# A four-layer graph network on one core: norm rows to ScalarE, edge counts by streaming, and SP begins all window loads of layers 0 and 2

## Chip, cores, metric

One NeuronCore of a Trainium2 chip runs the whole program. The metric is device time in microseconds (us), the median over a few executions. The engines are named as in the profile: PE (TensorE), DVE (VectorE), ACT (ScalarE), POOL (GpSimd) and SP (the sync engine, which only begins transfers); SPq and ACTq are the queues in which these engines issue, and PEld is the weight load of PE.

## The reference, cut to what matters

There are 100,000 nodes with 64 features, 50,000 edges sorted by their target, and four layers. All are pre-norm with a residual:

```python
h = maximum(layernorm(x), 0); x = x + L0(h)   # gcn with self loops, expmap0, proj
h = maximum(layernorm(x), 0); x = x + L1(h)   # relu(h[src] + attr@We + be), sum, MLP, leaky, layernorm
h = maximum(layernorm(x), 0); x = x + L2(h)   # mean over edges of h[src], linear
h = maximum(layernorm(x), 0); x = x + L3(h)   # relation attention, two linears
# L0: deg = segment_sum(ones, dst) + 1; out = sum over edges and the node itself of
#     (h@W)[src] * deg[src]**-.5 * deg[dst]**-.5, + b
```

So each layer begins from the rows `h`, which the stage before it writes to memory, and the number of edges of each node is needed from layer 0 on.

## The kernel before, in words

The nodes lie in 28 blocks of 3,584 (128 partitions x 28 rows of 64, tiles of 128x1792 f32, 0.9 MB), the edges in 28 tiles of 128x14. A stage is a loop over the 28 blocks. The stages in order are: a setup (tables, sort test, first edge of each window), `norm0` (first layer norm, edge counts), layer 0, layer 1, layer 2, the attention logits, layer 3.

**Order of work.** Every engine has an instruction stream of its own and runs it strictly in order. `rotate(engine, parts)` writes it: in step i it calls each part for block i minus the part's lag, in the order of the list. The first four or eight and the last steps are written out, the steps between are a hardware loop with four blocks in its body. Parts of different engines meet only in semaphores (`wait_ge`, `then_inc`). `layer(...)` chooses between two programs by a flag; with these inputs the `together` programs run.

**A layer's step.** POOL gathers the source rows of an edge tile from `h_even` or `h_odd` (L875). SP writes them to `messages_d` in edge order (`keep_edges`, L741). Each window of 128 nodes then needs its 128 edge rows from the place where its edges begin: `windows` (L751, L759) reads four edge numbers into registers, waits until the one-hot that last used the buffer is used, and begins four loads of 32 KB; seven such groups make a block. In layer 1 SP begins all seven; in layers 0, 2 and 3 SP begins groups 0, 2, 4, 6 (`SP_GROUPS`) and ACT groups 1, 3, 5 (`window_loads`, L1585). DVE writes a one-hot of the edges' targets for each group (L2161, three buffers in turn), PE multiplies rows by one-hot to sum them per node (`sums`, L1198), ACT copies the sums out (`z_turns`, L1529), PE multiplies by the weights, DVE scales, adds the bias, adds to X and makes the next norm.

**SP's step in a layer** is, in order: `keep_edges` (lag 1), `rows_of` (lag 2: waits until the stores of the same slot, four blocks back, have landed, then loads X and in layers 0, 1, 3 H), `windows` (lag 2: waits until the edge tile after it is stored), `store` (lag 3 + `last`: waits for `block_done`, then stores X and H). In layers 0 and 1 `last` is 2, in layers 2 and 3 it is 1.

**The norm.** DVE sums each row (`totals`), subtracts the mean in two halves into C[s % 2] (`centers`, L2210; L1868 in norm0), ACT squares the halves into H (L1418), DVE sums these (L1878), ACT takes the root (L1422; L1432 in norm0), DVE the reciprocal (L1886), and `relu_scaled` (L1890) writes `max(C, 0) * scale` to H, the next layer's rows; `block_done` follows.

**Norm0's counts.** For each of the seven one-hots (L1929) PE does four matmuls with the one-hot as weights and a column of ones as the moving operand (`counts`, L1061), one column of PSUM each; `take_counts` (L1936) copies 28 columns to `rdeg`. After norm0, and before layer 0's first index tile, DVE makes `dinv = 1 / sqrt(rdeg + 1)` and `1 / max(rdeg, 1)` (L1969 to L1978), with the root on ACT between.

Of the kernel before, what the change touches and what calls it, by code (L numbers as in the profile page):

```python
# [13 lines left out]
P = 128  # L14
N, E, D, ED, R = 100000, 50000, 64, 32, 16
NI = 28
# [16 lines left out]
GW4 = 4  # L33
# [101 lines left out]
def gnn_kernel(nc, x, src, dst, eattr, etype, W0, b0, We, be, W1, b1, W2, b2, eps_gin, gamma, beta,  # L135
# [4 lines left out]
    with ctx:  # L140
# [78 lines left out]
        iota = sb("iota", [P, P])  # L219
        ident_eps = nF[:, 0:P]  # L220
# [87 lines left out]
        COUNTS = [MP[0], MP[1], OP[0], OP[1]]  # L308
# [33 lines left out]
        onehot_used = signal("onehot_used", {p: 4 * GROUPS for p in ("norm0",) + NODE})  # L342
        counts_taken = signal("counts_taken", {"norm0": 4})
# [22 lines left out]
        std_ready = signal("std_ready", LN)  # L366
        usquared = signal("usquared", {"node0": 4})
# [167 lines left out]
        def _(sp):  # L535
# [194 lines left out]
            def layer_io(n, extra, tiles):  # L730
# [12 lines left out]
                def windows(k, s, i):  # L743
# [6 lines left out]
                    for g in range(GROUPS) if n == 1 else SP_GROUPS:  # L750
# [9 lines left out]
                last = 2 if n < 2 else 1  # L760
# [63 lines left out]
        def _(pool):  # L824
# [9 lines left out]
            step(nc.gpsimd.memset(ones[:, :], 1.0))  # L834
            step(nc.gpsimd.memset(ident[:, :], 0.0))
# [180 lines left out]
        def _(pe):  # L1016
# [47 lines left out]
            layer(pe, lambda: rotate(pe, [(counts, 0, 0)]), lambda: pe.sem_inc(passed, 1))  # L1064
# [345 lines left out]
        def _(act):  # L1410
# [18 lines left out]

            def norm0_root(k, s, i):  # L1430
# [3 lines left out]
            rotate(act, [(squares_of("norm0"), 0, 0), (norm0_root, 0, 0)])  # L1434
# [198 lines left out]
            act.wait_ge(even_in, 1)  # L1633
# [40 lines left out]
        def _(dve):  # L1674
# [217 lines left out]

            def block_ready(phase, k, s, i):
# [40 lines left out]
            def take_counts(k, s, i):  # L1934
                dve.wait_ge(onehot_used.sem, onehot_used.value("norm0", k, GROUPS * (s + 1)))
                step(v.tensor_copy(nodes(rdeg, k * 4 + s), COUNTS[s][:, 0:NI]))  # L1936
                dve.sem_inc(counts_taken.sem, 1)

            def norm_center(k, s, i):
                block_ready("norm0", k, s, i)  # L1940
                center(X[s], s)
# [8 lines left out]
            def norm0(k, s, i):  # L1950
                rstd("norm0", k, s, s + 1)
                relu_scaled(s)
                dve.sem_inc(block_done.sem, 1)

            def norm_beside_products():
                beside["stats"] = False
                o = [degree_onehot(g) for g in range(GROUPS)]
                rotate(dve, [o[0], (take_counts, 1, 1), o[1], (norm_variance, 1, VARIANCE_STEPS + 2), o[2], o[3],
                             (norm_center, 0, CENTER_STEPS), o[4], o[5], (norm0, 1, 2), o[6]], step)

            def norm_with_scattered():
# [3 lines left out]
                rotate(dve, [(norm_variance, 1, VARIANCE_STEPS + 2), (norm_center, 0, CENTER_STEPS), (norm0, 1, 2)], step)  # L1965
# [471 lines left out]
```

## Time and profile before

| | us |
|---|---|
| three runs | 5053.63, 5053.82, 5061.02 (median 5053.82) |
| the profiled execution | 5059.59 |
| its span, first to last instruction | 5057.9 |
| DVE / PE / POOL / ACT busy in it | 3988.4 / 3565.8 / 1945.7 / 1131.6 |
| mean granted TensorE clock | 0.863 |

The profile is of one execution. Its times are from the span's start. Busy time is that of an engine's instructions, without waits, branches, register work and the issue of transfers; for SP, whose work is the issue, the timeline lists the time each issue took. TensorE's clock is a share of 2.4 GHz. Idle time of an engine ahead of an instruction is given in brackets with what ended it.

### The profile page before, as it was taken

How to read it: one execution, taken by the hardware profiler on the slowest of the kernel's cores; microseconds unless marked ns; L12 is line 12 of the kernel's file. 1: busy time of each engine (PE TensorE's matmuls, PEld its weight loads, DVE VectorE, ACT ScalarE, POOL GpSimd, SP SyncE). 2: the span in 40 equal slices, each digit the busy share in tenths (PEclk: the TensorE clock that was granted, in tenths of full speed). 3: DMA queues.
4: the chain of work that ended last, by engine and by line, in shares of the span. 5: the costliest groups of instructions: out<-in, count | busy, mean ns of one | idle time of the engine just before them, and what ended most of it. 6: DMA issues, size and time to landing. Idle time of an engine off the chain costs nothing.

```text
span 5057.9 us, 73673 instructions
## 1 busy us (share of the span) xinstructions
PE 3565.8 (70%) x20763; PEld 2273.2 (45%) x20763; DVE 3988.4 (79%) x4144; ACT 1131.6 (22%) x1854; POOL 1945.7 (38%) x2019
## 2 busy tenths in 40 slices
PE   0577736666646888878715555399999999577777
PEld 0577724344324555555514444233333333266666
DVE  2777838888883888878848889699999999757777
ACT  0111103232322333333311122111111111033333
POOL 1000057444207443433037775166666666100000
PEclk9999996666668999889866666699999999789999
DMA  5445458878745555545427777422222222178886
GB/s 104 96 106 111 95 119 214 200 181 202 194 131 134 164 162 157 160 143 173 136 89 210 219 211 221 139 57 57 57 59 64 57 57 67 33 199 215 214 211 168
DMA packets 1242412, 706.18 MB, mean 140 GB/s; under 512 B 1151658, under 2 KB 1156113, under 8 KB 1241893
## 3 DMA queue, kind: packets, MB, share of 16 engines
q1 hardware_dynamic: 1033428, 597.89, 43.2%
q0 software_dynamic: 63568, 72.46, 7.0%
q10 hardware_dynamic: 145152, 33.09, 3.3%
q8 instruction: 72, 1.18, 0.1%
q14 instruction: 192, 1.56, 0.1%
HBM read 432.13 MB, written 279.94 MB: 141 GB/s over the span
## 4 chain that ended last, share of the span: by engine, by line
DVE 45%; PE 19%; issue 19%; DMA 4%; SPq 4%; POOL 3%; ACT 2%; DVEq 2%; ACTq 2%; POOLq 0%
DVE C L2363 10%; PE PS L1198 5%; DVE H L1890 3%; POOL GR L875 3%; DVE X L2195 3%; DVE A L2161 3%; DVE st L1878 3%; DVE C L2210 3%; DMA messages_d<-GR 3%; DVE PS L2204 3%; PE PS L1195 2%; DVE A L2184 2%; DVE A L2181 2%; DVE A L2223 2%; DVE A L1929 2%
## 5 line engine op out<-in xcount | busy, mean ns | idle before, releaser
L875 POOL DMA_INDIRECT GR<-h_odd,ix x1176 | 1141.9, 971 | 1087.7 <-issue 661.8
L875 POOL DMA_INDIRECT GR<-h_even,ix x784 | 775.9, 990 | 1179.2 <-DVEq L2151 712.5
L2363 DVE SCALAR_TENSOR_TENSOR C<-X,relcol,PS 128x896 f32<-128x896 f32 x896 | 962.2, 1140 | 61.0 <-PE PS L1381 29.0
L1381 PE MATMUL PS<-C,WR 128*64 128x512 f32 x3584 | 859.8, 605 | 18.7 <-DVE C L2363 17.0
L2161 DVE TENSOR_TENSOR A<-PS,local 128x512 f32<-128x512 f32 x784 | 530.7, 690 | 289.2 <-PE PS L1198 158.3
L1529 ACT ACTIVATE TT<-PS 128x512 f32<-128x512 f32 x448 | 243.9, 544 | 1314.3 <-PE PS L1198 1178.7
L1198 PE MATMUL PS<-A 128*64 128x128 f32 x3136 | 357.4, 341 | 226.2 <-DVE A L2161 118.2
L1198 PE MATMUL PS<-A,WIN 128*64 128x128 f32 x3136 | 361.6, 343 | 143.7 <-DVE A L2161 119.8
L1381 PEld LDWEIGHTS PS<-C,WR 128*64 128x64 f32 x3584 | 213.2, 135 | 539.2 <-DVE C L2363 393.7
L1061 PE MATMUL PS<-ones,A 128*128 128x1 f32 x1568 | 352.0, 353 | 136.0 <-DVE A L1929 132.5
L1061 PEld LDWEIGHTS PS<-ones,A 128*128 128x128 f32 x1568 | 342.7, 330 | 145.5 <-DVE A L1929 141.8
L1193 PE MATMUL PS<-ident,H 128*128 128x128 f32 x392 | 160.4, 409 | 334.7 <-DVE A L2161 198.7
L1198 PEld LDWEIGHTS PS<-A 128*64 128x64 f32 x3136 | 194.8, 162 | 328.6 <-DVE A L2161 102.5
L1878 DVE TENSOR_REDUCE st<-H 128x14 f32<-128x896 f32 x280 | 290.3, 1078 | 27.0 <-ACT H L1418 18.6
L1198 PEld LDWEIGHTS PS<-A,WIN 128*64 128x64 f32 x3136 | 196.2, 163 | 247.5 <-issue 115.6
L1418 ACT ACTIVATE H<-C 128x896 f32<-128x896 f32 x280 | 257.1, 945 | 223.9 <-DVEq L1870 126.8
L1195 PE MATMUL PS<-nF,H 128*128 128x128 f32 x784 | 197.6, 336 | 133.5 <-DVE A L2161 108.7
L1193 PEld LDWEIGHTS PS<-ident,H 128*128 128x128 f32 x392 | 67.5, 172 | 426.1 <-issue 241.5
L1195 PEld LDWEIGHTS PS<-nF,H 128*128 128x128 f32 x784 | 128.7, 202 | 248.2 <-DVE A L2161 133.5
L2195 DVE TENSOR_TENSOR X<-X,A 128x1792 f32<-128x1792 f32 x112 | 226.1, 2019 | 1.1
L1649 ACT ACTIVATE A<-GR 128x896 f32<-128x896 f32 x112 | 102.7, 943 | 463.3 <-DMA GR<-h_odd,ix 463.3
L1929 DVE TENSOR_TENSOR A<-iota,local 128x512 f32<-128x512 f32 x196 | 130.4, 690 | 90.5 <-PE PS L1061 58.4
(265 smaller groups left out, 5547.7 us busy)
## 6 DMA issues: line engine op xcount, KB each, us to landing
x_stream<-X SPq DMA_DIRECT2D x84, 896.0 KB, 3.8
X<-x_stream SPq DMA_DIRECT2D x84, 896.0 KB
h_even<-H SPq DMA_DIRECT2D x56, 896.0 KB, 5.3
messages_d<-GR SPq DMA_DIRECT2D x112, 448.0 KB, 5.5
h_odd<-H SPq DMA_DIRECT2D x56, 896.0 KB, 5.6
H<-h_odd SPq DMA_DIRECT2D x56, 896.0 KB
X<-in_x SPq DMA_DIRECT2D x54, 896.0 KB
A<-messages_d SPq DMA_DIRECT2D x1064, 32.0 KB
```

What stands on the lines that cost most here:

```text
L875: pool.indirect_dma_start(G[s][:, j * D:(j + 1) * D], None, SOURCE[phase], bass.IndirectOffsetOnAxis(ap=ix[s][:, j:j + 1], axis=0)).then_i ...
L1061: ins = nc.tensor.matmul(COUNTS[s][:, at:at + 1], ONEHOT[ONCE[g]][:, t * P:(t + 1) * P], ones[:, 0:1], start=True, stop=True)
L1195: nc.tensor.matmul(to, H[s][:, lo:lo + P], ident_eps[:, 0:P], start=True, stop=False)
L1198: ins = nc.tensor.matmul(to[w * D:(w + 1) * D, :], WIN[s % 2][:, (g * GW4 + t) * D:(g * GW4 + t + 1) * D], ONEHOT[ONCE[g]][:, t * P:(t + 1 ...
L1381: ins = nc.tensor.matmul(to[half * D:(half + 1) * D, :], weights, mask[:, lo:lo + SPLIT], start=r == 0, stop=r == RP - 1 + side)
L1418: nc.scalar.activation(half_of(H[s], half), half_of(C[s % 2], half), ACT.Square).then_inc(squared.sem, 1)
L1529: nc.scalar.activation(TT[:, lo:lo + width], AGG[q % 2][:, 0:width], ACT.Copy).then_inc(z_turned.sem, 1)
L1878: issue(v.tensor_reduce(spread_of(s, 0)[:, lo:hi], rows(H[s])[:, lo:hi, :], AX.X, ALU.add))
L1929: v.tensor_tensor(ONEHOT[ONCE[g]].rearrange("p (t e) -> p t e", e=P), iota[:, :].unsqueeze(1).broadcast_to([P, GW4, P]), spread(at, GW4, P ...
L2161: v.tensor_tensor(ONEHOT[ONCE[g]].rearrange("p (t e) -> p t e", e=P), SIDE[:, 0:P].unsqueeze(1).broadcast_to([P, GW4, P]), spread(at, GW4, P),
L2195: step(v.tensor_tensor(X[s][:, :], X[s][:, :], hidden_rows(s)[:, :], ALU.add))
L2363: v.scalar_tensor_tensor(out=to, in0=kinds, scalar=relcol[:, r:r + 1], in1=(TPS, TPD)[side][:, 0:CW], op0=ALU.is_equal, op1=ALU.mult).then ...
```

## The change

Five things are done.

1. **Window loads.** In layers 0 and 2 SP begins all seven groups (as in layer 1 before); ACT's `window_loads` leave these layers. `last` becomes 2 in layer 2.
2. **Norm rows.** In norm0 and in the `together` programs of layers 0, 1 and 2, `relu_scaled` leaves DVE. DVE gives the reciprocal with a semaphore and without waiting for its end (`scale_given`); ACT writes H with one Relu activation for each of the 28 rows of a partition, 128x64, the row's scale as a [128,1] operand (`normed_rows`, four quarters of seven); the last one signals `block_done`. DVE waits ahead of a block's centers until the block two before, which used the same C, is done (`rows_normed`).
3. **Edge counts.** Each one-hot of norm0 is now the moving operand, 512 columns, of one matmul whose weights are 128 columns of zeros but for one column of ones; seven accumulate in one bank (`COUNT_ROWS`), a row of counts for each group. ACT copies the bank (`counts_keep`), PE turns it with four transposes (`counts_turn`), DVE takes the counts from there. POOL has two more memsets in the setup.
4. **Order in norm0.** One-hots 0, 1, 2, then centers, counts, variance, one-hots 3, 4, reciprocal, one-hots 5, 6; ACT's root and rows have lag 1.
5. **Node factors.** They are made inside layer 0, at its second index tile.

```diff
-                    for g in range(GROUPS) if n == 1 else SP_GROUPS:
+                    for g in range(GROUPS) if n < 3 else SP_GROUPS:
...
-                last = 2 if n < 2 else 1
+                last = 2 if n < 3 else 1
...
-            def counts(k, s, i):
-                if i is None or i >= SLOTS:
-                    pe.wait_ge(counts_taken.sem, counts_taken.value("norm0", k, s - 3))
-                for g in range(GROUPS):
+            def counts(g):
+
+                def part(k, s, i):
                     pe.wait_ge(onehot_ready.sem, onehot_ready.value("norm0", k, GROUPS * s + g + 1))
-                    for t in range(GW4):
-                        at = g * GW4 + t
-                        ins = nc.tensor.matmul(COUNTS[s][:, at:at + 1], ONEHOT[ONCE[g]][:, t * P:(t + 1) * P], ones[:, 0:1], start=True, stop=True)
-                    ins.then_inc(onehot_used.sem, 1)
+                    nc.tensor.matmul(COUNT_ROWS[s % 2], one_column[:, GROUPS - g:GROUPS - g + P], ONEHOT[ONCE[g]],
+                                     start=g == 0, stop=g == GROUPS - 1).then_inc(onehot_used.sem, 1)
+                return part, 0, 0
+
+            def counts_turn(k, s, i):
+                pe.wait_ge(counts_kept.sem, counts_kept.value("norm0", k, s + 1))
+                if i is None or i >= 2:
+                    pe.wait_ge(counts_taken.sem, counts_taken.value("norm0", k, s - 1))
+                for t in range(GW4):
+                    ins = nc.tensor.transpose(COUNTS[s % 2][:, t * P:(t + 1) * P], count_rows[s % 2][:, t * P:(t + 1) * P], ident[:, :])
+                ins.then_inc(counts_turned.sem, 1)
+
+            def count_rounds():
+                c = [counts(g) for g in range(GROUPS)]
+                rotate(pe, [c[0], c[1], (counts_turn, 1, 0), *c[2:]])
...
+            def normed_rows(phase, quarter):
+                per = NI // 4
+
+                def part(k, s, i):
+                    act.wait_ge(scale_ready.sem, scale_ready.value(phase, k, s + 1))
+                    for node in range(quarter * per, (quarter + 1) * per):
+                        ins = nc.scalar.activation(H[s][:, node * D:(node + 1) * D], C[s % 2][:, node * D:(node + 1) * D], ACT.Relu,
+                                                   scale=spread_of(s, 0)[:, node:node + 1])
+                    if quarter == 3:
+                        ins.then_inc(block_done.sem, 1)
+                return part
...
+            def counts_keep(k, s, i):
+                act.wait_ge(onehot_used.sem, onehot_used.value("norm0", k, GROUPS * (s + 1)))
+                nc.scalar.activation(count_rows[s % 2], COUNT_ROWS[s % 2][:, :], ACT.Copy).then_inc(counts_kept.sem, 1)
+
+            def norm0_parts(counting):
+                n4 = [(normed_rows("norm0", q), 1, 0) for q in range(4)]
+                return [(squares_of("norm0"), 0, 0), (norm0_root, 1, 0), n4[0], n4[1], *counting, n4[2], n4[3]]
...
-                    return [t[0], square, (u_squares, AHEAD + 1, 0), root, t[1], (lengths, AHEAD + 1, 0), first, t[2], second,
-                            t[3], third]
+                    n4 = [(normed_rows("node0", q), AHEAD + 2, 0) for q in range(4)]
+                    return [t[0], square, (u_squares, AHEAD + 1, 0), root, t[1], (lengths, AHEAD + 1, 0), n4[0], n4[1], t[2], n4[2], t[3], n4[3]]
...
-                    return [(attribute_tiles, 0, 0), t[0], h[0], root2, t[1], r[0], square, h[1], root, t[2], r[1], h[2], t[3], r[2],
-                            h[3], r[3], square2, (message_tiles, 0, 0)]
+                    n4 = [(normed_rows("node1", q), AHEAD + 2, 0) for q in range(4)]
+                    return [(attribute_tiles, 0, 0), t[0], h[0], root2, t[1], r[0], square, n4[0], h[1], root, n4[1], t[2], r[1], h[2], n4[2],
+                            t[3], r[2], h[3], r[3], n4[3], square2, (message_tiles, 0, 0)]
...
-                    return [t[0], first, t[1], square, second, t[2], root, third, t[3]]
+                    n4 = [(normed_rows("node2", q), AHEAD + 2, 0) for q in range(4)]
+                    return [t[0], n4[0], t[1], n4[1], n4[2], square, t[2], n4[3], root, t[3]]
...
+            def scale_given(phase, k, s, nth):
+
+                dve.wait_ge(std_ready.sem, std_ready.value(phase, k, nth))
+                v.reciprocal(spread_of(s, 0), spread_of(s, 1)).then_inc(scale_ready.sem, 1)
+
+            def rows_normed(phase, k, s, i):
+
+                if i is None or i >= 2:
+                    dve.wait_ge(block_done.sem, block_done.value(phase, k, s - 1))
...
-                rotate(dve, [o[0], (take_counts, 1, 1), o[1], (norm_variance, 1, VARIANCE_STEPS + 2), o[2], o[3],
-                             (norm_center, 0, CENTER_STEPS), o[4], o[5], (norm0, 1, 2), o[6]], step)
+                rotate(dve, [o[0], o[1], o[2], (norm_center, 0, CENTER_STEPS), (take_counts, 1, 1), (norm_variance, 1, VARIANCE_STEPS + 2),
+                             o[3], o[4], (norm0, 1, 0), o[5], o[6]], step)
...
+                    if n == 0 and i == 1:
+                        node_factors()
...
-                    return [o[0], x_sum, o[1], x_center, scaled(0), o[2], var, o[3], (lengths, late, 2), o[4], give, o[5],
+                    return [o[0], x_sum, o[1], x_center, scaled(0), o[2], var, o[3], (lengths, late, 2), give, o[4], o[5],
                             (shortened, late, 4), o[6]]
```

## Rows read from the trace of the kernel before

**Rows 1.** Busy time by stage, core 0: norm0, layer 0, layer 2.
```profile
150.00:648.00 498.00, 352.02 (x1568) 342.71 (x1568) 378.03 (x478) 62.00 (x86) 0.00 (x0) 1.00 0.48 105
648.00:1510.00 862.00, 509.35 (x2744) 316.68 (x2744) 681.28 (x654) 247.06 (x337) 377.66 (x392) 0.70 0.72 179
...
2590.00:3252.00 662.00, 339.79 (x2352) 266.58 (x2352) 536.40 (x510) 119.75 (x196) 398.25 (x392) 0.66 0.66 194
```

**Rows 2.** Instructions of line L1890 in norm0: duration min/median/max, first and last start.
```profile
L1890 DVE SCALAR_TENSOR_TENSOR H<-C,st x28: 2024/2024/2027, 185.8 to 639.5; 128x1792 f32<-128x1792 f32 x28
```

**Rows 3.** Groups of instructions: ACT squares, and roots with and without a bias column.
```profile
L1418 ACT ACTIVATE H<-C 128x896 f32<-128x896 f32 x280 | 257.1, 945 | 223.9 <-DVEq L1870 126.8 <-DVEq L2212 75.3 <-issue 21.8
...
L1422 ACT ACTIVATE st<-st,lneps 128x28 f32<-128x28 f32 x112 | 34.8, 311 | 14.2 <-DVEq L1879 13.9
...
L1432 ACT ACTIVATE st<-st 128x28 f32<-128x28 f32 x28 | 6.3, 226 | 283.4 <-DVEq L1948 283.4
```

**Rows 4.** Timeline of SP in layer 2: start us, us, what.
```profile
2918.43 0.35 SPq L689 DMA_DIRECT2D x_stream<-X  x1
...
2919.98 0.40 SPq L741 DMA_DIRECT2D messages_d<-GR  x1
...
2928.21 9.63 SPq L759 DMA_DIRECT2D A<-messages_d  x16
2940.56 0.36 SPq L689 DMA_DIRECT2D x_stream<-X  x1
```

**Rows 5.** Timeline of SP in layer 1, the last two across a loop end.
```profile
1923.90 17.78 SPq L759 DMA_DIRECT2D WIN<-messages_d  x28
...
2011.38 0.38 SPq L689 DMA_DIRECT2D h_even<-H  x1
2018.39 0.41 SPq L721 DMA_DIRECT2D GB<-edge_attr_d  x1
```

**Rows 6.** Timeline of SP in layer 0.
```profile
1108.52 0.35 SPq L689 DMA_DIRECT2D x_stream<-X  x1
...
1114.69 0.41 SPq L656 DMA_DIRECT2D X<-in_x  x1
...
1119.70 9.68 SPq L759 DMA_DIRECT2D A<-messages_d  x16
```

**Rows 7.** Timeline of SP: first and last of 28 window starts, layers 0 and 2.
```profile
706.25 9.57 SPq L759 DMA_DIRECT2D A<-messages_d  x16
...
1423.98 9.46 SPq L759 DMA_DIRECT2D WIN<-messages_d  x16
...
2636.30 9.10 SPq L759 DMA_DIRECT2D A<-messages_d  x16
...
3194.41 10.93 SPq L759 DMA_DIRECT2D WIN<-messages_d  x16
```

**Rows 8.** Timeline of ACT in layer 2: a group of window loads.
```profile
2915.76 1.87 ACTq L1585 DMA_DIRECT2D WIN<-messages_d  x4
```

**Rows 9.** Timeline of DVE in norm0: second one-hot of two steps, idle in brackets.
```profile
414.48 0.69 DVE L1929 TENSOR_TENSOR A<-iota,local 128x512 f32<-128x512 f32 x1 [2.09 <-PE PS L1061]
...
431.77 0.69 DVE L1929 TENSOR_TENSOR A<-iota,local 128x512 f32<-128x512 f32 x1 [2.08 <-PE PS L1061]
```

**Rows 10.** PE: 512-column matmuls of layer 1 by form; window products of layer 2, timeline.
```profile
L1231 PE MATMUL PS<-TT,bd 128*128 128x512 f32 x168 | 96.8, 659 | 0.0
...
2913.09 0.66 PE L1198 MATMUL PS<-A 128*64 128x128 f32 x8 [1.92 <-DVE A L2161]
...
2926.18 1.12 PE L1198 MATMUL PS<-A,WIN 128*64 128x128 f32 x8 [4.44 <-DVE A L2161]
```

**Rows 11.** Timeline of ACT and DVE in layer 1.
```profile
1963.90 1.78 ACT L1418 ACTIVATE H<-C 128x896 f32<-128x896 f32 x2
...
1964.88 2.08 DVE L1878 TENSOR_REDUCE st<-H 128x14 f32<-128x896 f32 x2 [0.49 <-ACT H L1418]
```

**Rows 12.** Timeline of POOL: the first gather of layer 0.
```profile
663.25 0.97 POOL L875 DMA_INDIRECT GR<-h_even,ix  x1 [520.89 <-DVEq L2151]
```

More of the change, by code:

```diff
@@ L219, in gnn_kernel @@
         iota = sb("iota", [P, P])
+        one_column = sb("one_column", [P, P + GROUPS])
         ident_eps = nF[:, 0:P]
@@ L305, in gnn_kernel @@
         OP = [PS[:, 1024 + 512 * i:1536 + 512 * i] for i in range(4)]
-        COUNTS = [MP[0], MP[1], OP[0], OP[1]]
+        COUNTS = [MP[0], MP[1]]
+        COUNT_ROWS = [OP[0], OP[1]]
+        count_rows = [TT[:, 512 * i:512 * (i + 1)] for i in range(2)]
         TURN_BANKS = {"edge0": MP, "edge1": TP, "edge2": MP, "edge3": MP}
@@ L342, in gnn_kernel @@
         onehot_used = signal("onehot_used", {p: 4 * GROUPS for p in ("norm0",) + NODE})
+        counts_kept = signal("counts_kept", {"norm0": 4})
+        counts_turned = signal("counts_turned", {"norm0": 4})
         counts_taken = signal("counts_taken", {"norm0": 4})
@@ L366, in gnn_kernel @@
         std_ready = signal("std_ready", LN)
+        scale_ready = signal("scale_ready", {p: 4 for p in LN})
         usquared = signal("usquared", {"node0": 4})
@@ L834, in _ @@
             step(nc.gpsimd.memset(ones[:, :], 1.0))
+            step(nc.gpsimd.memset(one_column[:, :], 0.0))
+            step(nc.gpsimd.memset(one_column[:, GROUPS:GROUPS + 1], 1.0))
             step(nc.gpsimd.memset(ident[:, :], 0.0))
@@ L1432, in norm0_root @@
                 nc.scalar.activation(st[:, 8 + 2 * (s % 2) + 1, :], st[:, 8 + 2 * (s % 2), :], ACT.Sqrt).then_inc(std_ready.sem, 1)
-            rotate(act, [(squares_of("norm0"), 0, 0), (norm0_root, 0, 0)])
+            def counts_keep(k, s, i):
[4 more added lines that the diff above has]
+                return [(squares_of("norm0"), 0, 0), (norm0_root, 1, 0), n4[0], n4[1], *counting, n4[2], n4[3]]
+            act.wait_ge(even_in, 1)
+            layer(act, lambda: rotate(act, norm0_parts([(counts_keep, 0, 0)])), lambda: rotate(act, norm0_parts([])))
             act.wait_ge(sqrt_in, 1)
@@ L1631, in act_layer @@
                 layer(act, together, apart)
-            act.wait_ge(even_in, 1)
             act_layer(0)
@@ L1934, in take_counts @@
             def take_counts(k, s, i):
-                dve.wait_ge(onehot_used.sem, onehot_used.value("norm0", k, GROUPS * (s + 1)))
-                step(v.tensor_copy(nodes(rdeg, k * 4 + s), COUNTS[s][:, 0:NI]))
+                dve.wait_ge(counts_turned.sem, counts_turned.value("norm0", k, s + 1))
+                step(v.tensor_copy(nodes(rdeg, k * 4 + s).rearrange("p (g t) -> p g t", t=GW4),
+                                   COUNTS[s % 2][:, :].rearrange("p (t g) -> p g t", t=GW4)[:, 0:GROUPS, :]))
                 dve.sem_inc(counts_taken.sem, 1)
@@ L1940, in norm_center @@
                 block_ready("norm0", k, s, i)
+                rows_normed("norm0", k, s, i)
                 center(X[s], s)
@@ L1950, in norm0 @@
             def norm0(k, s, i):
-                rstd("norm0", k, s, s + 1)
-                relu_scaled(s)
-                dve.sem_inc(block_done.sem, 1)
+                scale_given("norm0", k, s, s + 1)
             def norm_beside_products():
@@ L2111, in part @@
                         center(X[s], s)
+                    elif beside["stats"]:
+                        scale_given(phase, k, s, s + 1)
                     else:
@@ L2124, in second_give @@
             def second_give(k, s, i):
+                if beside["stats"]:
+                    scale_given("node1", k, s, 2 * s + 2)
+                    return
                 rstd("node1", k, s, 2 * s + 2)
@@ L2204, in totals, with centers @@
                 return lambda k, s, i: step(v.tensor_reduce(stat(s, 0), rows(of(s)), AX.X, ALU.add))
-            def centers(of):
+            def centers(of, node=None):
                 def part(k, s, i):
+                    if node:
+                        rows_normed(node, k, s, i)
                     for half in range(2):
@@ L2313, in apart @@
                 def apart():
+                    if n == 0:
+                        node_factors()
                     rotate(dve, look_ahead + message_part + chain_part + carry_part, step)
```

33 lines of the change are left out of this document (17 added, 16 removed).

## Prediction, made before the change was run

> **What bounds the kernel now.** I read the windows by stage first. Norm0 gives VectorE (DVE) 378 of 498 us and TensorE (PE) 352 at a granted clock of 1.00; layer 0 gives DVE 681 of 862, layer 2 DVE 536 of 662, both with TensorE's clock at 0.70 and 0.66 [rows 1]. So DVE looks like the bound, at three quarters to four fifths of each of these layers, and the instruction that the change takes from it is 2.02 us once a block [rows 2]. The second view is the timeline of SP in layer 2, and it says something else: after SP has begun a block's two stores at 2918.43 it begins the edge store, then the next rows, and the first window load only at 2928.21; sixteen window loads take 9.63 us, and at 2940.56 the next stores follow, a wait of 2.7 us later [rows 4]. SP does all of this in order, so 22.1 us hold 19.7 us of SP's own chain: DVE and SP are within 2.7 us of one another. In layer 0 the same chain is 11.2 us from the stores to the first window load [rows 6]. The third view is layer 1, where SP begins all 28 window loads already: 17.78 us, 2.54 for each group of four [rows 5].
>
> **Window loads to SP (layers 0 and 2).** ACT loses three groups of four a block, a group being 1.87 us of its queue [rows 8]; SP gains them. SP's price is read where it does just this: 17.8 us in place of 9.6 to 9.7, so +8.1 a block [rows 4, 5]. The loads themselves are the same bytes.
> Layer 2: the SP chain becomes stores, 9.8 to the first window load, 17.8, and 0.3 to the next stores: 27.9. I take 27.6, since the store lag grows by one: the rows then wait for their slot's stores to land (5.7 us in layer 0, after 0.5 us of issue [rows 6]) and no longer load against the edge store, which still has two 0.9 MB stores ahead of it. That landing, not the DVE, is what the next window load waits for. Bounds 26.4 (edge store 1.2 us sooner) and 28.2. Before, the 27 steps from window start 2636.30 to 3194.41 take 558 [rows 7]. The first three have no stores ahead of the edge store; I estimate 4.5 + 17.8 = 22.3 for each. So 24 x 27.6 + 3 x 22.3 = 729, +171. From 3194.41 to the layer's end are 58 us, because DVE is behind; it won't be then, and one block's remaining work, some 49, takes their place: -9.
> Layer 0: 11.3 + 17.8 + 0.3 = 29.4, and 24 for each of the first three, against 718 for the 27 steps from 706.25 to 1423.98 [rows 7]: 778, +60. The tail of 86 us to the layer's end becomes some 60, for the same reason: -26. Sum +34.
> Loop ends: with 28 loads a block in its body, SP in layer 1 stands still from 2011.76 to 2018.39 after the last stores of a trip [rows 5]; I expect the same gap three times in each of layers 0 and 2. Its first 6 us pass while the stores land, so I book 1.5 each: +4.5 a layer (nothing to 6.6 each).
> Layer 0 +38, layer 2 +167. Slack elsewhere doesn't help: nothing of this chain waits for DVE, ACT or PE once SP is last. The Trainium skill (DMA: Bandwidth & Descriptors, Issuing engines are not separate DMA queues) says that starting transfers from several engines saves only the sequencer's starting time, usually small beside the transfer. The rows here agree on what is saved and not on its being small. By that rule the move costs nothing, which is the first rival.
>
> **Norm rows to ACT.** DVE loses 2.02 us a block (56.7 us in each of norm0 and three layers) and a pause of 0.3. ACT gains 28 activations of 128x64 with a scale column. None is in the trace. An activation is 945 ns at 896 columns and 226 at 28, so 0.83 ns a column; a column operand adds 85 (311 against 226) [rows 3]; two halves back to back take 1.78 [rows 11], so one starts 0.835 after the other, 0.09 above its columns. That makes 0.05 + 0.09 + 0.08 = 0.22 us, 6.2 a block, 1.55 a quarter. Bounds 0.14 (column operand hidden) and 0.34 (no overlap); I take 0.22, as nothing separates these instructions. The Trainium skill (ScalarE: Activation LUTs, Rules for kernel authors) would leave a relu or a product on VectorE; 6.2 against 2.02 agrees, and by it the edit pays only where ACT is idle beside DVE.
> Layers 0 and 2: ACT has room (247 and 120 us busy [rows 1]), and what DVE gains is hidden behind SP: nothing. Block_done comes some 10 us later, but store lag 5 leaves over a step.
> Layer 1: the relu is not on the chain. DVE's next reduction waits 0.49 us for ACT's squares [rows 11], which wait for PE's first result; without the relu DVE reaches that wait 2.3 us sooner and stands there. The four products then let the next PE group start 1.2 us earlier, but the new quarter (1.55) stands ahead of ACT's second hidden quarter: +0.2 a block, and 4 us later at the layer's end: +9. Bounds -15 (0.14 each) and +35 (0.34 each, and a refetch at ACT's loop end). SP's stores move 9 us later there and use up SP's wait for the messages.
>
> **Edge counts by streaming.** 28 matmuls of one column (12.6 us a block [rows 1]) become seven of 512 columns and four transposes (0.7). A 512-column matmul is 96.8 / 84 = 1.15 us at layer 1's clock of 0.89 [rows 10]: 1.0 at 2.4 GHz, 1.7 at 1.2 GHz. In that ratio eight window products take 0.66 or 1.12; the 1.12 stands behind a pause of 4.44 us [rows 10]. DVE by itself would need 17.3 (414.48 to 431.77), less 2.3 for the relu and 2.1 for the wait on PE [rows 9]: 12.9. It won't get there, for two reasons. The fourth to seventh one-hots are written within 2.4 us at the step's end, and the next step's first one-hot needs buffer 0 back from the seventh matmul. And centers must wait for the block two before, whose rows ACT finishes only after keeping the counts. From the start of the totals to the fourth one-hot is 12.9 - 2.0 - 2.4 = 8.5; four matmuls 4.0 or 6.8; keeping the counts 0.65; the last two quarters 3.1; then the totals of the next step: 16.3 at 2.4 GHz, 19.1 at 1.2 GHz. PE stands 8 us in every step, longer than the 4.44 us, so I lean to the lower clock and take 18.5: +1.2 x 27 = +32 (-27 to +49).
>
> **The added waits and small edits.** PE's four transposes (counts_turn) wait for ACT's counts_keep, and the third to seventh count matmuls are queued behind them; ACT keeps the counts 0.65 us after the seventh matmul and PE comes to the transposes after two matmuls of the next step, 2 us, so nothing is late; without that cover it would be the difference. ACT's scale_ready wait stands ahead of counts_keep, but the scale is ready before the seventh matmul is done. In layers 0 to 2 DVE's wait for block_done ahead of centers is for a block whose rows ACT finished a step earlier: nothing, and up to 6 us if ACT fell a step behind. The reciprocal of the scale no longer waits for its own end (within the 0.3). Two POOL memsets go to the setup, where PE waits for the weights: nothing, or under 1 us. The new factor part holds DVE 13 us between the first two index tiles and the third; the gathers of those two tiles run beside it, each of 14 transfers at 0.97 us, 13.6 at the least [rows 12].
>
> **Factors moved.** They stood between norm0 and the first gather, which begins at 663.25 [rows 12], 13 us for two long reciprocals and what is around them. Now they lie beside the first gathers. What comes last instead: counts turned (+4), ACT's 6.2 for 2.0, the last store's landing of some 6 us [rows 6]: gather at about 657, -6. Cover gone, they would cost the 13 again.
>
> **Sum.** 32 - 6 + 38 + 9 + 167 = +240 on a span of 5057.9. The profiled execution took 5059.6, 1.7 around the span; the median shown is 5053.8, 5.8 below it. 5059.6 + 240 - 5.8 = 5293.8; I say 5294. A measurement here tells 0.2%, 10 us, from no change.
>
> **Rivals.** (a) SP's groups are cheap, ends faster: the 2.54 us of a group contain waiting that vanishes when ACT no longer issues beside it. The sum moves by 27 x 7 x 2 = 378 us for each us of group price (both layers), so it is nought at 1.9, ACT's own 1.87 [rows 8], and at 1.6, where DVE is again the bound, it is 240 - 355 = -115: 4939. For: ACT does a group in 1.87. Against: layer 1, where ACT issues none, has 2.54 [rows 5]. Chance 0.07; another 0.03 for a price that ends near no change. (b) TensorE stays at 2.4 GHz in norm0: 32 becomes -27, 5235. For: clock 1.00 today. Against: the 8 us pauses. 0.15. (c) Layer 1 follows DVE, -2.3 a block: 5294 - 9 - 64 = 5221. Against: the 0.49 us wait. 0.10. (d) The activations take 0.34: norm0 +1.7 more a step (+46), layer 1 +26: 5366. 0.13. Forecast 0.52.
>
> **Numbers.** (b), (c) and the forecast's bounds (layer 2 -29 to +14, layer 0 and 2 loop ends +31, norm0 -59 to +17) give 5190 at the low side, (d) and the same bounds 5385 at the high side; (a) and 0.05 beyond are left out. Slower by over 0.2%: 0.89; within: 0.03; faster: 0.08.
>
> **What would show it.** Layer 2's window loads x28 in 17.8 us and steps of 27 to 28; layer 0's of 29 to 30, with DVE idle before one-hots for want of window rows; SP never waiting for block_done there; norm0's steps of 16 to 19 with its clock below 1.00; layer 1 within 10 us of 1080; small activations every 0.22 us. I am wrong if SP's group is under 2 us or if SP waits for stores in neither layer.

## Result and the profile after

The changed kernel takes 5205.95 us (median of 4 runs, 5197.14 to 5213.78), the kernel before 5054.15 on the same chip: ratio 1.0297, 95% interval 1.0274 to 1.0319. It is 152 us slower. 5294 was forecast, 240 more than before, with a range of 5190 to 5385: the time lies in the range, 16 us above its lower end, and the forecast is 88 us too high.

The stages are measured between marks that every kernel has: SP's first edge store of layers 0, 1 and 2 (`messages_d<-GR`), POOL's first gather of the logits, the end of the span.

| us | to layer 0 | layer 0 | layer 1 | layer 2 | logits, layer 3 | span |
|---|---|---|---|---|---|---|
| before | 682.0 | 856.4 | 1076.0 | 641.8 | 1801.8 | 5057.9 |
| after | 713.7 | 885.7 | 1022.0 | 786.1 | 1803.2 | 5210.8 |
| difference | +31.7 | +29.3 | -54.0 | +144.3 | +1.4 | +152.7 |
| forecast | +26 | +38 | +9 | +167 | 0 | +240 |

The windows by stage, after (columns as in [rows 1]; norm0, layers 0, 1, 2):

```profile
150.00:697.00 547.00, 261.27 (x504) 105.45 (x504) 329.58 (x458) 268.26 (x898) 1.98 (x2) 0.76 0.44 96
697.00:1572.00 875.00, 505.43 (x2744) 302.64 (x2744) 619.80 (x625) 427.35 (x1120) 376.13 (x391) 0.64 0.66 177
1572.00:2598.00 1026.00, 804.49 (x4704) 549.71 (x4704) 778.86 (x703) 524.55 (x1400) 395.94 (x392) 0.90 0.54 157
2598.00:3403.00 805.00, 363.47 (x2352) 278.85 (x2352) 483.02 (x476) 297.91 (x980) 395.65 (x392) 0.61 0.54 160
```

Against [rows 1] DVE is less busy in every stage (layer 2: 483 us for 536) while layers 0 and 2 are longer: no engine of the table is the bound there. TensorE's mean clock in norm0 is 0.76 in place of 1.00.

SP in layer 2, after (answers to [rows 4]):

```profile
2942.99 0.36 SPq L695 DMA_DIRECT2D x_stream<-X  x1
2943.44 0.39 SPq L695 DMA_DIRECT2D h_odd<-H  x1
2944.04 0.75 SPq L747 DMA_DIRECT2D messages_d<-GR  x1
2949.25 0.35 SPq L664 DMA_DIRECT2D X<-x_stream  x1
2952.17 17.75 SPq L765 DMA_DIRECT2D A<-messages_d  x28
2970.20 0.35 SPq L695 DMA_DIRECT2D x_stream<-X  x1
```

The step is 27.2 us (27.0 in the mean inside the loop), and all of it is SP's own chain: 9.2 from the stores to the first window load, 17.75 for 28 loads, 0.3 to the next stores. Most of the 9.2 are waits for transfers to land (the stores ahead of the X load, the edge store ahead of the windows); SP waits for no other engine. SP at a loop end of layer 0, after:

```profile
1120.87 0.36 SPq L695 DMA_DIRECT2D x_stream<-X  x1
1121.32 0.38 SPq L695 DMA_DIRECT2D h_odd<-H  x1
1128.25 0.39 SPq L747 DMA_DIRECT2D messages_d<-GR  x1
...
1134.74 17.37 SPq L765 DMA_DIRECT2D A<-messages_d  x28
1152.74 0.35 SPq L695 DMA_DIRECT2D x_stream<-X  x1
```

The gap of 6.9 us from 1121.32 to the next issue is the one that layer 1 had before [rows 5]. It takes the place of most of the wait for the stores to land, and the step is 31.9, where the steps beside it are 28.5 to 28.8.

A step of norm0, after, DVE and then ACT (timeline, idle in brackets):

```profile
420.99 2.02 DVE L1905 TENSOR_REDUCE st<-X 128x28 f32<-128x1792 f32 x1 [2.02 <-ACT H L1454]
...
428.98 1.29 DVE L1979 TENSOR_TENSOR A<-iota,local 128x512 f32<-128x512 f32 x2 [0.33 <-DVE st L1999]
...
431.94 0.69 DVE L1979 TENSOR_TENSOR A<-iota,local 128x512 f32<-128x512 f32 x1 [0.89 <-PE PS L1066]
```
```profile
411.23 3.45 ACT L1454 ACTIVATE H<-C,st 128x64 f32<-128x64 f32 x14 [1.58 <-DVE st L1936]
416.95 0.60 ACT L1466 ACTIVATE TT<-PS 128x512 f32<-128x512 f32 x1 [2.27 <-PE PS L1066]
417.44 3.44 ACT L1454 ACTIVATE H<-C,st 128x64 f32<-128x64 f32 x14
```

DVE's totals at 420.99 wait 2.02 us for ACT's last rows, which end at 420.88 and stood behind the keeping of the counts, which waited 2.27 us for PE's seventh matmul. That is the chain the forecast named.

The small activations and the count matmuls (groups of instructions; busy us, mean ns, idle before):

```profile
L1454 ACT ACTIVATE H<-C,st 128x64 f32<-128x64 f32 x3136 | 780.0, 335 | 43.0 <-DVE st L1936 43.0
...
L1066 PE MATMUL PS<-A,one_column 128*128 128x512 f32 x392 | 253.2, 789 | 269.3 <-DVE A L1979 269.3
```

780.0 / 3136 is 0.249 us of busy time for each small activation. From the start of one to the start of the next it is 0.24, since the ends overlap: (3.45 - 0.335) / 13 in the first row of ACT above. 0.22 was forecast.

### The profile page after: what moved, and what is told of

It reads as the page before. It is cut to its first block, busy times and chain, and to the rows that moved or that the text cites. A ratio compares the mean times of both kernels' runs of the same rounds, so it can differ in the third digit from the quotient of the medians.

```text
span 5210.8 us, 74353 instructions
## 1 busy us (share of the span) xinstructions
PE 3486.4 (67%) x19699; PEld 2036.2 (39%) x19699; DVE 3766.1 (72%) x4032; ACT 1876.1 (36%) x5018; POOL 1941.5 (37%) x2021
## 4 chain that ended last, share of the span: by engine, by line
DVE 23%; PE 20%; SPq 19%; issue 17%; DMA 11%; ACT 6%; POOL 2%; ACTq 1%; DVEq 1%; POOLq 0%
SPq L765 11%; DVE C L2425 9%; DMA messages_d<-GR 6%; PE PS L1216 3%; PE PS L1066 3%; DMA h_odd<-H 3%; ACT H L1454 3%; SPq L757 2%; POOL GR L883 2%; PE PS L1399 2%; SPq L664 2%; PE PS L1213 2%; PE PS L1259 2%; DVE A L2283 2%; PE PS L1260 1%
## 5 line engine op out<-in xcount | busy, mean ns | idle before, releaser
L1399 PE MATMUL PS<-C,WR 128*64 128x512 f32 x3584 | 861.5, 606 | 18.9 <-DVE C L2425 17.1
L1454 ACT ACTIVATE H<-C,st 128x64 f32<-128x64 f32 x3136 | 780.0, 335 | 43.0 <-DVE st L1936 43.0
L1568 ACT ACTIVATE TT<-PS 128x512 f32<-128x512 f32 x448 | 242.6, 541 | 1116.3 <-PE PS L1216 1084.7
L1216 PE MATMUL PS<-A 128*64 128x128 f32 x3136 | 373.6, 352 | 296.3 <-DMA A<-messages_d 250.5
L1216 PE MATMUL PS<-A,WIN 128*64 128x128 f32 x3136 | 374.9, 353 | 200.6 <-DMA WIN<-messages_d 159.5
L1066 PE MATMUL PS<-A,one_column 128*128 128x512 f32 x392 | 253.2, 789 | 269.3 <-DVE A L1979 269.3
L1066 PEld LDWEIGHTS PS<-A,one_column 128*128 128x128 f32 x392 | 92.4, 256 | 410.2 <-DVE A L1979 340.4
L1700 ACT ACTIVATE TT<-PS 128x512 f32<-128x512 f32 x56 | 33.4, 597 | 534.1 <-PE PS L1399 534.1
```

Of the source, the lines that this page charges most:

```text
L1066: nc.tensor.matmul(COUNT_ROWS[s % 2], one_column[:, GROUPS - g:GROUPS - g + P], ONEHOT[ONCE[g]], start=g == 0, stop=g == GROUPS - 1).then_ ...
L1216: ins = nc.tensor.matmul(to[w * D:(w + 1) * D, :], WIN[s % 2][:, (g * GW4 + t) * D:(g * GW4 + t + 1) * D], ONEHOT[ONCE[g]][:, t * P:(t + 1 ...
L1399: ins = nc.tensor.matmul(to[half * D:(half + 1) * D, :], weights, mask[:, lo:lo + SPLIT], start=r == 0, stop=r == RP - 1 + side)
L1454: ins = nc.scalar.activation(H[s][:, node * D:(node + 1) * D], C[s % 2][:, node * D:(node + 1) * D], ACT.Relu, scale=spread_of(s, 0)[:, no ...
L1568: nc.scalar.activation(TT[:, lo:lo + width], AGG[q % 2][:, 0:width], ACT.Copy).then_inc(z_turned.sem, 1)
```

## Experiments

All times are medians, each ratio is to the kernel before on the same chip (5066.85 us for e1 to e4, 5063.1 for e5, e6, e8 and e11, 5061.71 for the rest). Line numbers in these kernels are shifted. Their stages:

| us | to layer 0 | layer 0 | layer 1 | layer 2 | rest |
|---|---|---|---|---|---|
| e1_loads_back | 714.9 | 810.4 | 1026.6 | 671.2 | 1798.1 |
| e2_loads_alone | 682.2 | 883.3 | 1079.7 | 781.2 | 1801.0 |
| e3_rows_layer1 | 682.3 | 859.5 | 1036.8 | 642.4 | 1804.5 |
| e4_rows_layer1_padded | 682.6 | 856.7 | 1045.9 | 642.6 | 1797.1 |
| e5_norm0_alone | 711.2 | 860.7 | 1044.7 | 642.5 | 1798.4 |
| e6_norm0_keep_last | 671.0 | 858.6 | 1047.8 | 643.3 | 1798.3 |
| e7_counts_only | 680.0 | 857.4 | 1076.9 | 641.8 | 1799.0 |
| e8_rows_layers_0_1 | 682.5 | 805.8 | 1022.4 | 645.7 | 1796.1 |
| e9_shift_only | 682.3 | 860.6 | 1068.8 | 642.7 | 1799.4 |
| e10_five_groups | 682.7 | 861.6 | 1079.5 | 659.6 | 1790.1 |
| e11_lag_one | 682.4 | 881.2 | 1075.2 | 792.7 | 1804.6 |
| e12_best_parts | 672.0 | 810.8 | 1031.6 | 642.5 | 1800.6 |

**e1_loads_back.** From the changed kernel; ACT's three groups stand in its lists where they stood before.

```diff
-                    for g in range(GROUPS) if n < 3 else SP_GROUPS:
+                    for g in range(GROUPS) if n == 1 else SP_GROUPS:
...
-                    return [t[0], n4[0], t[1], n4[1], n4[2], square, t[2], n4[3], root, t[3]]
+                    return [t[0], first, n4[0], t[1], n4[1], n4[2], square, second, t[2], n4[3], root, third, t[3]]
```

> The changed kernel with groups 1, 3, 5 of the window loads of layers 0 and 2 begun by ACT again (the store lag in layer 2 stays 2, since ACT writes the rows at lag 5). Theory: SP's chain alone made these two layers longer, 29 us in layer 0 and 144 us in layer 2 (first edge store to last store, after against before). With it gone they fall back to 825 and 634 us or below: 5206 - 173 = 5033 us, and as low as 4925 if DVE is the bound there and its 2 us a block count. Rival: ACT's small activations stand ahead of the loads that ACT begins, the window rows come late, and layer 2 keeps steps of over 23 us: 5100 or more.

5015.92 us, ratio 0.9896 (0.9879 to 0.9912). The loads alone turn the change from a gain of 1% into a loss of 3%. Layer 0 falls to 810, below the 856 of before: with SP no longer last, DVE's 2 us a block count. The rival holds in part: layer 2 stays 29 us longer than before. Some 9 of these stand at its three loop ends, where SP and ACT both stop now; SP, then ACT:

```profile
2863.39 0.38 SPq L715 DMA_DIRECT2D h_odd<-H  x1
2870.71 0.39 SPq L767 DMA_DIRECT2D messages_d<-GR  x1
```
```profile
2870.50 0.60 ACT L1607 ACTIVATE TT<-PS 128x512 f32<-128x512 f32 x1 [6.38 <-issue]
```

The other 20 us are steps of 21 to 22.5 and a longer tail, with DVE, ACT and SP close to one another; what they are made of wasn't taken apart.

**e2_loads_alone.** From the kernel before, this edit alone.

```diff
-                    for g in range(GROUPS) if n == 1 else SP_GROUPS:
+                    for g in range(GROUPS) if n < 3 else SP_GROUPS:
...
-                last = 2 if n < 2 else 1
+                last = 2 if n < 3 else 1
```

> The kernel before with only the first part of the change: SP begins all window loads of layers 0 and 2, and the store lag of layer 2 is 2. Theory: steps of 27.0 us in layer 2 and 28.6 in layer 0, as in the changed kernel, whatever DVE does: 5054 + 29 + 144 = 5227 us; norm0 and layer 1 as before. Rival: the long steps need ACT's rows too (stores wait for ACT), then layer 2 stays below 24 us a step and the time is under 5150.

5230.29 us, 1.0315 (1.0295 to 1.0334). Layers 0 and 2 take 883 and 781 us, in the changed kernel 886 and 786: with or without rows on ACT it is the same step. SP in layer 2 of this kernel:

```profile
2966.69 0.36 SPq L715 DMA_DIRECT2D x_stream<-X  x1
...
2975.68 17.71 SPq L785 DMA_DIRECT2D A<-messages_d  x28
2993.67 0.35 SPq L715 DMA_DIRECT2D x_stream<-X  x1
```

**e3_rows_layer1** and **e4_rows_layer1_padded.** The rows edit in `node1` only, and the same with two memsets of one column a block:

```diff
             def second_give(k, s, i):
+                if beside["stats"]:
+                    for c in range(2):                  # e4 only
+                        v.memset(pad_out[:, c:c + 1], 0.0)
+                    scale_given("node1", k, s, 2 * s + 2)
+                    return
```

> The kernel before with only the norm rows of layer 1 moved to ACT. Forecast on record: +9 us. Theory now, from the changed kernel's trace, where layer 1 took 54 us less: 5054 - 54 = 5000 us, of which some 25 us are three stalls of DVE at loop ends (6.7 and 1.9 us at 2018 us in the kernel before, none in the changed one; DVE's loop body there has 265 instructions before and 257 after) and the rest is shorter steps. Rival: layer 1 is shorter only because norm0 and layer 0 leave SP in another phase: then within 10 us of 5054.

> As e3_rows_layer1, with two memsets of one column on DVE in each block of layer 1, so that DVE's loop body has 265 instructions again. If the stall at the loop end comes from the length of the body: DVE stands some 6.7 us at each of three loop ends again, and the time is e3 plus some 25 us. Rival: the length is not what matters, the memsets cost their own time, 28 x 2 x 0.06 = 3 us.

e3: 5020.59, 0.9902 (0.9886 to 0.9919). e4: 5028.47, 0.9931 (0.9914 to 0.9948); these intervals overlap, and the verdict rests on layer 1, which e4 has 9 us longer. DVE at a loop end, in the kernel before, in e3 and in e4:

```profile
2018.58 0.17 DVE L2150 COPY ix<-src_q 128x14 int32 x1 [6.71 <-issue]
2020.68 0.69 DVE L2161 TENSOR_TENSOR A<-PS,local 128x512 f32<-128x512 f32 x1 [1.93 <-issue]
```
```profile
2002.09 0.18 DVE L2269 COPY ix<-src_q 128x14 int32 x1 [3.19 <-issue]
```
```profile
2007.45 0.18 DVE L2269 COPY ix<-src_q 128x14 int32 x1 [3.34 <-issue]
2009.56 0.69 DVE L2282 TENSOR_TENSOR A<-PS,local 128x512 f32<-128x512 f32 x1 [1.93 <-issue]
```

DVE waits for no semaphore there ("issue"). The second stall comes back with the eight instructions (two in each of the body's four blocks), the first stays at half its size. The 265 and 257 of the expectations leave out DVE's semaphore instructions, which the trace lists as well: with them a turn of this loop is 299 instructions before, 287 in e3 and 295 in e4. So e4 did not restore the length, and length alone is neither shown nor ruled out by it.

**e5_norm0_alone** and **e6_norm0_keep_last.** From the kernel before, norm0 and the factors as in the changed one; e6 with

```diff
-                return [(squares_of("norm0"), 0, 0), (norm0_root, 1, 0), n4[0], n4[1], *counting, n4[2], n4[3]]
+                return [(squares_of("norm0"), 0, 0), (norm0_root, 1, 0), *n4, *counting]
```

> The kernel before with only norm0 changed (streamed counts, its rows on ACT, its new order, the node factors moved into layer 0). Theory: the step of norm0 is set by a chain through three engines (from DVE's totals to the fourth one-hot 8 us, then PE's matmuls, ACT's keeping of the counts, ACT's last two quarters, then the totals of the next block): 18.7 us in place of 17.3, the first edge store of layer 0 comes 32 us later, and the rest is as before: +32 us. Rival: the later factors give time back in layer 0, then +20 or less.

> As e5_norm0_alone, with ACT keeping the counts after all four quarters of rows instead of between the second and the third. Theory: DVE's totals wait only for ACT's rows, which then end 2.5 to 3 us sooner in each step: steps of 16 us, 75 us less than e5, 40 us below the kernel before. Rival: the ring of three one-hot buffers holds DVE anyway, since the next step's first one-hot needs the seventh matmul: steps stay within 0.5 us of 18.7.

e5: 5060.21, 0.9997 (0.9987 to 1.0006). Layer 0 begins 29 us later as expected, and 31 us come back in layer 1, whose program is the unchanged one. DVE at a loop end of layer 1 in e5 is simply busy:

```profile
2034.05 0.18 DVE L2269 COPY ix<-src_q 128x14 int32 x1 [0.64 <-DVE X L2316]
```

e6: 5018.47, 0.9909 (0.9892 to 0.9927), 42 us less than e5, where 75 were expected. Against the kernel before, only 11 us of its gain are norm0; 28 are layer 1, where its stalls are absent as in e5. DVE's totals wait for nothing now:

```profile
413.34 1.90 DVE L2022 TENSOR_TENSOR A<-iota,local 128x512 f32<-128x512 f32 x3 [3.58 <-PE PS L1088]
415.15 2.01 DVE L1948 TENSOR_REDUCE st<-X 128x28 f32<-128x1792 f32 x1
...
430.39 1.90 DVE L2022 TENSOR_TENSOR A<-iota,local 128x512 f32<-128x512 f32 x3 [3.60 <-PE PS L1088]
```

Steps of 17.05 us: the ring of three buffers, the rival, is next, 3.6 us of waiting for PE a step. But the chain through ACT was indeed what set the 18.7 of e5 and the changed kernel.

**e7_counts_only.** As e5 with `relu_scaled` on DVE and the factors between norm0 and layer 0.

> The kernel before with only the streamed counts and the new order of DVE's parts in norm0; the rows stay on DVE. Theory: without ACT's rows in the chain the step is DVE's own work, 13.5 us as in e6_norm0_keep_last, plus 2.4 for the relu and about 1 of waiting for the seventh matmul: 16.8 us against 17.3, so 14 us less than the kernel before. Rival: the lower clock of TensorE alone made the step of 18.7, then it stays above 18 and the time is 25 us more than before.

5057.04, 0.9994 (0.9983 to 1.0005). The step is 17.05, against 17.3 before and 16.8 expected; layer 0 begins 2 us earlier, where 14 us were expected. DVE does 2.4 us more a step than in e6 and waits 2.03 for PE in place of 3.6, at a mean clock of 0.79: with the ring last, the relu costs nothing on DVE and ACT's rows win nothing. Layer 0 begins 9 us sooner in e6 at the same step, with the factors moved. The rival, the lower clock alone, is out.

**e8_rows_layers_0_1.** From the kernel before, the rows edit for `node0` and `node1` alone.

> The kernel before with the norm rows of layers 0 and 1 alone moved to ACT: no loads moved, norm0 and layer 2 as before. Theory from e1_loads_back (layer 0 46 us shorter there, 810 against 856) and e3_rows_layer1 (layer 1 39 to 50 us shorter): 5067 - 46 - 45 = 4976 us, 1.8% below the kernel before, and faster than both kernels of this case. Rival: layer 0 was shorter in e1 because the factors and norm0 moved, then 5067 - 45 = 5020.

4956.15, 0.9789 (0.9766 to 0.9812): 107 us faster than before, and by the two ratios (0.9789 / 1.0297) 4.9% faster than the changed kernel. Layer 0 takes 51 us less. DVE of this kernel, the same instruction in two steps:

```profile
1083.71 2.03 DVE L2316 TENSOR_TENSOR X<-X,A 128x1792 f32<-128x1792 f32 x1
...
1110.12 2.02 DVE L2316 TENSOR_TENSOR X<-X,A 128x1792 f32<-128x1792 f32 x1
```

26.4 us a step where the kernel before has 28.0 to 28.7: the relu and its pause.

**e9_shift_only.** The kernel before with

```diff
             def norm_with_scattered():
+                for _ in range(224):
+                    v.memset(pad_out[:, 0:1], 0.0)
```

> The kernel before, with 224 instructions added to DVE's program in a branch that is never executed, ahead of layer 1; nothing that runs is different. e5_norm0_alone has layer 1's DVE loop body unchanged (265 instructions), 32 places earlier in the program, and lost the stalls at the three loop ends there (6.7 and 1.9 us each in the kernel before), with layer 1 31 us shorter. Theory: only the place of the body in DVE's program decides; with the shift of 224 it stands at the same place modulo 256 as in e5, the stalls are gone, layer 1 takes 1045 us in place of 1076, and the time is 31 us less. Rival: the stalls went for another reason (the absolute place, or what the other engines do): within 10 us of the kernel before.

5056.3, 0.9992 (0.9981 to 1.0002). Layer 1 is 7 us shorter, not 31. DVE at the same loop end:

```profile
2020.62 0.17 DVE L2272 COPY ix<-src_q 128x14 int32 x1 [6.55 <-issue]
2021.18 0.69 DVE L2285 TENSOR_TENSOR A<-PS,local 128x512 f32<-128x512 f32 x1 [0.38 <-DVE ix L2272]
```

The second stall is gone, so an unexecuted branch of 224 instructions does move it; the first stays. The run did not reach the place it aimed at: with the semaphore instructions counted, the body begins at 2724 in DVE's program and e5's at 2462, 262 instructions apart and not 256. So it says nothing against a rule by the place modulo 256; see "Open".

**e10_five_groups** and **e11_lag_one.** From the kernel before, in layer 2 SP with groups 0, 1, 2, 4, 6, ACT with two and lag 2; and e2 with `last = 2 if n < 2 else 1`.

> The kernel before with SP beginning five of the seven groups in layer 2 (0, 1, 2, 4, 6) and ACT two, store lag 2. Theory: SP's chain is a sum, so two groups at 2.54 us fewer than in e2_loads_alone make 27.0 - 5.1 = 21.9 us a step, near the 21.6 of the kernel before: within 12 us of it. Rival: any group more on SP already costs its whole 2.5 us a step, as SP was level with DVE: 24 us a step, 60 us more.

> As e2_loads_alone, with layer 2's store lag back at 1 as in the kernel before. The forecast read 9.8 us from the stores to the first window load in the kernel before and 17.8 for the 28 loads: 27.9 a step with lag 1, against 27.0 measured with lag 2, so some 15 to 25 us more than e2_loads_alone. Rival: the lag plays no part once SP is last, the time is within 10 us of e2_loads_alone.

e10: 5074.42, 1.0027 (1.0017 to 1.0036). Layer 2 is 18 us longer, for 12 expected at most: the steps are the sum's 21.7 to 21.9, and the rest stands at the loop ends, where SP has a gap of 6.8 us now (its loop body grew from 214 to 259 instructions, a transfer counted once):

```profile
2921.88 12.61 SPq L786 DMA_DIRECT2D WIN<-messages_d  x20
2934.66 0.35 SPq L716 DMA_DIRECT2D x_stream<-X  x1
2935.12 0.38 SPq L716 DMA_DIRECT2D h_odd<-H  x1
2942.30 0.39 SPq L768 DMA_DIRECT2D messages_d<-GR  x1
```

e11: 5239.36, 1.035 (1.0333 to 1.0367), layer 2 11.5 us longer than in e2. SP no longer waits ahead of the X load, and still comes to the windows 9.3 us after the stores:

```profile
2974.44 0.36 SPq L715 DMA_DIRECT2D x_stream<-X  x1
...
2975.49 0.74 SPq L767 DMA_DIRECT2D messages_d<-GR  x1
2976.52 3.31 SPq L684 DMA_DIRECT2D X<-x_stream  x1
2983.72 17.75 SPq L785 DMA_DIRECT2D A<-messages_d  x28
```

So the lag is worth 0.2 to 0.3 us a step in the loop; the larger part of the 11.5 is the start, where the long steps begin with the third step (27.7, for 21.9 in e2). The last wait ahead of the windows is the landing of the edge store in both.

**e12_best_parts.** e8 with e6's norm0 and the late factors.

> The kernel before with what was worth having: streamed counts with ACT keeping them last, rows of norm0, layers 0 and 1 on ACT, factors moved; window loads and layer 2 as before. Sum of the stages measured apart: first edge store at 671 (e6_norm0_keep_last) in place of 682, then layers as in e8_rows_layers_0_1: 10 us less than that kernel, 4946 us on that chip, 2.3% below the kernel before. Rival: the factors in layer 0, where DVE is last now, give the 10 us back: equal to e8_rows_layers_0_1.

4950.24, 0.9771 (0.9749 to 0.9794): not told apart from e8. Layer 0 begins 10 us sooner and is 5 us longer, with the factors on the engine that is last there: so much of the rival holds. Layer 1 is 9 us longer, and that is neither: 14 of the 18 steps in the middle of it are of the longer kind, 34 us and over, and 7 of 18 in e8 (see layer 1 below).

## Why the prediction was right in sign and too high

**Window loads: right place, 32 us too high.** SP's chain sets both layers; e1 and e2 show it from both sides, and no engine's relief changes it. The 17.8 us for 28 loads came out at 17.4 to 17.75. Rival (a), a cheap group, is out: SP pays 2.5 us also in e10 for each of five. The over-sized term is "27.6, since the store lag grows by one" and 29.4 in layer 0: they measured 27.0 and 28.7. The lag gives the 0.3 us booked for it (e11). What the forecast had too long is its start, the 9.8 us from the stores to the first window load. The pause of 0.5 us ahead of the edge store that [rows 4] shows is not the reason, as steps before without it have 9.7 to 9.9 as well:

```profile
2897.06 0.35 SPq L689 DMA_DIRECT2D x_stream<-X  x1
...
2898.11 0.73 SPq L741 DMA_DIRECT2D messages_d<-GR  x1
...
2906.92 9.76 SPq L759 DMA_DIRECT2D WIN<-messages_d  x16
```

It is the stretch from the edge store to the first window load, 8.8 us here and 8.2 in e11, with the same lag and SP last. Why the edge store lands sooner there is not shown; the DMA engines are less busy (0.54 of the time in layer 2 after, 0.66 before [rows 1]). Layer 2: 27 steps of 713.6 us where 729 + 4.5 were forecast, the tail -11 for -9. Loop ends cost 2.7 to 3.4 each, not 1.5.

The Trainium skill (DMA: Bandwidth & Descriptors, Issuing engines are not separate DMA queues) calls the starting time that a second engine saves usually small beside the transfer; here, with 28 loads of 32 KB a block, it was the bound, and taking the second engine away cost 3.2% (e2). The measurement decides.

**Norm0: right, within 6 us.** The chain is the one in the forecast: 8.0 us to the fourth one-hot (8.5 forecast), four matmuls at the lower clock, the keeping, 3.4 for two quarters (3.1). The steps are 18.2 and 19.3 in turn, 18.7 in the middle of the stage and 18.5 in the mean of all 27, as forecast. The kernel before has 17.1 in the mean, not the 17.3 of the two steps in [rows 9], so norm0 is +39 and not +32; the factors are -7 for -6. Rival (b) is out by the clock of 0.76; and e6 shows what hung on it: even at 0.78 the step was 17.05 once the counts no longer stood ahead of the rows.

**The small activations: right kind, 0.22 for 0.24.** Rival (d), 0.34, is out. An estimate from the figures of the Trainium skill (ScalarE: Activation LUTs, What ACT_TABLE_LOAD costs) is 186 + 53 + 93 = 332 ns for 64 columns with one pointer operand, and with 93 ns of overlap 239 ns from one to the next; the trace has 335 and 240 ns and agrees.

**Layer 1: wrong, -54 for +9.** Rival (c) has nearly the size, -64, and is not the mechanism. The step of the forecast that failed is "the relu is not on the chain". Two things made the 54. First, 31 us are DVE's stalls at the three loop ends (25 us of idle in the kernel before, which the forecast didn't read, and a longer wait for ACT's root in the step behind each): e5 has layer 1's program unchanged, no stall, and 31 us less. Second, some 23 us are the rows (e5 to the changed kernel, 1044.7 to 1022.0; 16 us from e6 to e12). DVE in layer 1, after, against 0.49 of waiting in [rows 11]:

```profile
1973.48 2.08 DVE L1918 TENSOR_REDUCE st<-H 128x14 f32<-128x896 f32 x2 [2.12 <-ACT H L1436]
...
2008.00 2.08 DVE L1918 TENSOR_REDUCE st<-H 128x14 f32<-128x896 f32 x2 [3.00 <-ACT H L1436]
```

The wait did grow, as forecast, and this step of 34.5 us has gained nothing. But steps of 32.8 to 33.5 stand between such steps, 12 of 18 in the middle of the layer, where the kernel before has 34.3 to 34.7 in most. The long steps have one wait that the short ones lack: DVE's reciprocal waits 0.6 to 1.0 us for ACT's root, which stands behind ACT's first hidden quarter, which waits for PE. ACT, then DVE:

```profile
2003.18 0.69 ACT L1576 ACTIVATE HT<-PS,b1c 128x512 f32<-128x512 f32 x1 [2.02 <-PE PS L1249]
```
```profile
2004.10 0.33 DVE L1936 RECIPROCAL st<-st 128x28 f32<-128x28 f32 x1 [0.83 <-ACT st L1440]
```

In the kernel before this wait, 0.8 to 1.0 us, stands in nearly every step. Why PE's product is in time for some steps and not for others is open.

**Nothing hidden was free elsewhere.** The forecast booked the relu of layers 0 and 2 at nothing "behind SP", and e2 against the changed kernel confirms it (883 and 886 us, 781 and 786). Take SP away and it is worth 51 us in layer 0 (e8). The parts of this change don't add: by their ratios the loads are +160 us alone, the rows of layers 0 and 1 -107, norm0 -2, which would make +51; together they are +150. Two gains of that sum are not there in the whole: the 51 us of layer 0 are worth nothing behind SP, and the 31 us of layer 1's stalls stand in the -107 and in the -2 and can go only once.

**The range: partly luck.** The bounds that the forecast names would add up to a range of some 5130 to 5410, not 5190 to 5385. And the total lies inside because errors of very different kinds fitted into it: the layer 1 bound was -15 to +35, and -54 came.

**Open, and what the counts say.** Where DVE's loop-end stalls come from. In DVE's program, with every instruction counted that the trace lists, layer 1's loop body stands like this (the place is counted in the program, the length is that of a turn in the trace as well):

| kernel | begins at | instructions | reach into a third block of 256 | stalls at a loop end, us |
|---|---|---|---|---|
| before, e2, e10, e11 | 2500 | 299 | 33 | 5.1 to 6.7, then 1.9 to 2.4 |
| e7 | 2499 | 299 | 32 | 6.4 to 6.7, then 1.1 |
| e4 | 2500 | 295 | 29 | 3.3, then 1.9 |
| e3 | 2494 | 287 | 15 | 3.2 |
| e9 | 2724 | 299 | 1 | 6.6 |
| e5, e6 | 2462 | 299 | -5 | none |
| e8 | 2459 | 287 | -20 | none |
| changed, e1, e12 | 2421 | 287 | -58 | none |

The fourth column cuts the program into blocks of 256 instructions, with one offset of 50 for all kernels, chosen so that it fits (50 to 55 do). A body that reaches into a third block has the stall, one that lies in two has none, and this holds for all 78 loops of DVE with bodies of over 180 instructions in these kernels. For SP and ACT, with a transfer as the two instructions that the trace lists and an offset of their own, such a cut fits 49 of 52 and 38 of 43 loops. The Trainium skill (Runtime: NRT & Kernel Launch, Instruction fetch mechanics) has an engine's instruction memory refilled in blocks of 256 instructions, and a taken branch to a target outside the current two of them wait until the target's block is fetched; the table agrees. It is a fit made after the runs: no run moved a body across that line on purpose, the profile says only that DVE waits for nothing shown, and why the stall is 6.7 in one kernel and 3.2 in another stays open.

## What to carry to other kernels

Ask which queue issues in order, and add its issue times up as for an engine: here SP, which the busy table doesn't list, was within 2.7 us of DVE in layer 2, and 8.1 us of issue a block moved to it made the step 5.4 us longer (27.0 for 21.6). Then price an edit against what is last after the other edits: a relu off DVE was worth 51 us in layer 0 or nothing, by who began the loads. And read the loop ends: an idle time released by "issue" there can go, or come, with edits far away in the program, so a gain in a stage nobody touched is checked with the stage's own program unchanged. When the place of a loop body is the suspect, count every instruction, those that only wait or signal too.

## What the hardware showed that was not expected

- DVE stood 5.1 to 6.7 and then 1.9 to 2.4 us at each loop end of a body of 299 instructions, 3.2 us in a kernel with 287, and nothing in others with 287 or 299; 224 instructions in a branch that never runs removed the second stall.
- SP stood 6.8 to 7.3 us from one issue to the next at loop ends with bodies of 215 (e1), 259, 347, 351 and 358 instructions (a transfer counted once), and not in layers 0 and 2 with 214 or 219.
- SP takes 2.5 us to begin four loads at addresses read from a table, ACT 1.87.
